# Half of the weight rotations moved behind the out-projection, with time-step sums, own statistics and LayerNorm re-ordered

## The chip, the cores and the metric

One Trainium2 chip; the kernel runs as one program on 8 cores. Each core computes its own 256 of the 2048 tokens and, for the state that reaches them, scans all tokens before them (a core with fewer tokens before its own works on masked zeros, so all cores do the same work). The metric is the device time of the slowest core in microseconds; less is better. Engines: TensorE (PE), VectorE (DVE), ScalarE (ACT), GpSimd (POOL), SyncE (SP, which issues most of the DMAs).

## The reference

```python
def attn(u, ...):                        # a state-space (Mamba-2 like) layer
    z, xBC, dt_raw = split(u @ in_proj_w.T)
    x, B, C = split(silu(causal_conv(xBC) + conv_b))
    dt = softplus(dt_raw + dt_bias); A = -exp(A_log)
    y = chunked_scan(x, dt, A, B, C) + x * D     # chunks of 64, 64 heads of 16, state 128
    yg = y * silu(z)
    return (yg * rsqrt(mean(yg * yg) + EPS) * norm_weight) @ out_proj_w.T
def ffn(x, ...):
    x = fwht(x * SU_ug) / SCALE                  # Walsh-Hadamard transform over 512
    x = silu(x @ W_gate.T * ...) * (x @ W_up.T * ...)
    x = fwht(x * SU_dp) / SCALE                  # over 2048
    return x @ W_down.T * (Wscale_dp * SCALE)
x = L0_attn_u                                    # (1, 2048, 512), float32
x = x + attn(layernorm(x), ...)
x = x + ffn(layernorm(x), ...)
```

## The kernel before

All products that carry precision are done as three products of rounded parts (high x high, low x high, high x low); ACT makes a high part with a Copy, DVE or POOL makes the low part with a subtraction.

Two phases, each one block of five hand-written instruction streams (one for each engine, in order, joined by semaphores). `scan_phase`: the core's own 256 tokens are projected (`project_own`), then the gate z (`project_z`), then four blocks b = 0 to 3 of the tokens before them, of 512, 512, 512 and 256 tokens. Each block has ten projections in slots i = 0 to 9: slot 0 gives the time steps dt, slots 1 to 9 the nine tiles of B and x, which ACT takes from one of the two banks of PSUM `pj` (`evacuate`) and DVE convolves (`conv`, two tiles at a time, three taps each). What else runs in a block is written out by hand in each engine's loop and in the tables `ROT_AT`, `ROWS_AT`, `NORM_AT` and `AFTER_SUM`:

- the own scan of four chunks (`own_scan`, `diagonal`, `from_state`, ...) lies between the projections of block 0 and the first three of block 1;
- block b-1 is turned into rows (`rows`), weighted (`weigh`, DVE) and summed into the state (`add_rows`) in block b;
- `finish_dt` (DVE) ends the softplus of block b and writes `d_a`; `decay_sums` (PE) sums it over time in a `pj` bank after slot `AFTER_SUM[b]`; ACT takes the exponential (`suf_exp`, `decay_to_end`), which must be done before that bank is used again;
- `norm` (DVE), `root` (POOL), `apply` (ACT), `transpose_norm` (PE), `high_part` (ACT) and `low_part` (DVE) normalise and transpose the tokens of block b+1 (group g = b+2) at the slots of `NORM_AT`;
- the FFN's Walsh-Hadamard transform over the 2048 inner channels is moved partly onto `W_down`: `rotate` multiplies one of 16 tiles of `W_down` (128 x 512) by `tile_had`, ACT copies the result back (`take_rotated`), and SP stores it in a scratch tensor in HBM; all 16 rotations lie in blocks 1 to 3.

`out_phase`: `out_tile` runs the out-projection over eight channel tiles for two token halves (OT = 2) into `o_ps`; the gate's RMS factor is taken on the way (`n_ps`, POOL's power, `g_rs`); DVE adds the residual and takes the LayerNorm's statistics; POOL takes the root; DVE applies it; PE transposes into `f_xt_ps`, does the 512-wide Hadamard transform (`hr_ps`), and the FFN loop of 16 steps `gate_up`, `transform`, `down` follows, which reads the gate and up weights and the rotated `W_down` from HBM.

Of the kernel before, what the change touches and what calls it, by code (L numbers as in the profile page):

```python
# [16 lines left out]
ALU = mybir.AluOpType  # L17
# [46 lines left out]
AFTER_DT, AFTER_SUM = 2, (8, 7, 7, 8)  # L64
# [25 lines left out]
assert len(ROT_SLOTS) == NI  # L90
# [25 lines left out]
def build(nc, a, out, csd, csg, rotd):  # L116
    with ExitStack() as outer:
# [14 lines left out]
        had32 = sb("had32", [P, P])  # L132
        fv_in = outer.enter_context(nc.semaphore("ffn_vectors_in"))
        scan_phase(nc, a, ident, x1, y, z, spare, w_hi, w_lo, xt_hi, xt_lo, fv, had32, fv_in, csd, csg, rotd)
# [13 lines left out]
        out_phase(nc, a, ident, x1, y, z, spare, w_hi, w_lo, xt_hi, xt_lo, fv, had32, gu_raw, dn_raw, gu_in, dn_in,  # L148
                  load_gu, load_dn, out)
# [7 lines left out]
def scan_phase(nc, a, ident, x1, y, z, spare, w_hi, w_lo, xt_hi, xt_lo, fv, had32, fv_in, csd, csg, rotd):  # L157

    with ExitStack() as ctx:
# [85 lines left out]
        tile_had = sb("tile_hadamard", [P, P])  # L245
# [47 lines left out]
        csp_step, csp_ready, cs_written = sem("csp_step"), sem("csp_ready"), sem("cs_written")  # L293
# [35 lines left out]
        def xt_bank(g, k):  # L329

            return (t_ps, x_ps[:, 0:512], x_ps[:, 512:DI], s_ps)[k] if g < 2 else s_ps if g == 2 or g == 3 and k < 3 else t_ps
# [38 lines left out]
        def _(sp):  # L370
# [30 lines left out]
            sp.wait_ge(csp_ready, 1)  # L401
# [46 lines left out]
            for n in range(NI):  # L448
                store_rot(n)
                if 1 <= n and n + RRING - 1 < NI:  # L450
                    load_rot(n + RRING - 1)
                if n == 9:
                    sp.wait_ge(xnt_ps, KD * (NBK + 1))
                    ov = a["w_out"].rearrange("(t p) d -> p t d", p=P)
                    for i in range(2):
                        sp.dma_start(o_raw[:, i * 4:(i + 1) * 4], ov[:, i * 4:(i + 1) * 4]).then_inc(o_in, 16)
            sp.wait_ge(fv_in, 16)
            for i in range(RRING):
                sp.wait_ge(w_in[RRING + i], 16 * (1 + NI // RRING))

        @block.gpsimd
        def _(pool):
# [45 lines left out]
            def own_decays():  # L508
# [16 lines left out]
                nc.gpsimd.tensor_tensor(csp[:, 2, :], work[3][lo, :], csp[:, 1, :], ALU.subtract).then_inc(csp_ready, 1)  # L525
                pool.wait_ge(csp_ready, 1)
# [86 lines left out]
            for b in range(NBK):  # L613
                if b == 1:
                    last_times_cb(3)
                for i in range(NB):
# [27 lines left out]
                    if b == 1 and i == 7:  # L644
                        root(4)
                    if b == 2 and i % 2 == 1:
                        gate(i // 2)
                    if b == NBK - 1 and i < TI:
                        low_out(i)
# [7 lines left out]
        def _(act):  # L657
# [148 lines left out]

            SPLIT = C_B + 5
# [33 lines left out]
            for b in range(NBK):  # L841
# [4 lines left out]
                take_rotated(b, 0)  # L846
                if b == 0:
# [9 lines left out]
                for i in range(1, NB + 1):  # L857
                    if i == AFTER_SUM[b] + 1:
                        act.wait_ge(suf_ps, b + 1)
                        if b >= 2:  # L860
                            act.wait_ge(xw_done, SI0[b - 1])
                        if b >= 3:
                            act.wait_ge(decayed, b - 2)
                        nc.scalar.activation(ew[b % 2][:, 0:SUB[b] + 1, :].rearrange("p s h -> p (s h)"),
                                             sum_bank(b)[:, 0:(SUB[b] + 1) * NH], ACT.Exp).then_inc(suf_exp, 1)
# [6 lines left out]
                    if b == 1 and i == 9:  # L872
                        apply(4, 0)
                        apply(4, 1)
                    if i == 1 and b:
# [50 lines left out]
                    if b == NBK - 1 and i <= TI:  # L926
                        high_out(i - 1)
                    if b == NBK - 1 and i == 7:
                        silu(b, C_B, C_B + 3)
                    if i == 8 and 1 <= b < NBK - 1:  # L930
                        silu(b, C_B, SPLIT)
            b = NBK - 1
# [6 lines left out]
        def _(dve):  # L939
# [66 lines left out]
            def take_dt(b):  # L1006

                dve.wait_ge(dtt_ps, b + 1)
                if b == 0:
                    dve.wait_ge(csp_ready, 1)  # L1010
# [111 lines left out]
            norm(1)  # L1122
# [4 lines left out]
            nc.vector.scalar_tensor_tensor(w1, v, -1.0, v, ALU.mult, ALU.max).then_inc(o_nabs, 1)  # L1127
            dve.wait_ge(o_u, 1)
# [49 lines left out]
            finish_dt(0)  # L1178
# [3 lines left out]
            own_state(2)  # L1182
            conv(0, 3)
            times_dt(3)
            add_diagonal(2)
            weights_to_end(0)
# [3 lines left out]
            first_times_cb(3, 2)  # L1190
            dve.wait_ge(consts_in, 3 * 16)
# [8 lines left out]
            for b in range(1, NBK):  # L1200
# [6 lines left out]
                for i in range(2, NB + 1):  # L1207
                    if b == NBK - 1 and i == 7:
# [5 lines left out]
                    if b < NBK - 1 and i == 6:  # L1214
                        finish_dt(b)
# [11 lines left out]
                    if i == 7 and b == 1:  # L1227
                        norm(4)
                    if i == 9:
                        conv(b, 4)  # L1230
# [18 lines left out]
        def _(pe):  # L1249
            def transpose_norm(g, k):  # L1250
# [9 lines left out]
                if g == 3 and k < 3:  # L1260
                    pe.wait_ge(b_copied, k + 1)
                if g == 3 and k == 3:
                    pe.wait_ge(rot_done, sum(slot < (1, 8) for slot in ROT_SLOTS))
                if g == 4:
                    pe.wait_ge(rot_done, sum(slot < (2, 2 * (k + 1)) for slot in ROT_SLOTS))
# [4 lines left out]
            def rotate(b, i):  # L1270
# [8 lines left out]
                if b == 1 and i == 9:  # L1279
                    pe.wait_ge(xt_lo_done, KD * 4)  # L1280
                if b == 2:
                    pe.wait_ge(xt_lo_done, KD * 4 + min(i // 2, KD))
                if b == NBK - 1:
                    pe.wait_ge(xt_lo_done, KD * 5)
# [80 lines left out]
            def rows(b, s):  # L1365
# [5 lines left out]
                if b == 0 and s:  # L1371
# [11 lines left out]
                if last:  # L1383
                    pe.wait_ge(rot_done, NI)
# [222 lines left out]
def out_phase(nc, a, ident, x1, y, z, spare, w_hi, w_lo, xt_hi, xt_lo, fv, had32, gu_raw, dn_raw, gu_in, dn_in,  # L1607
              load_gu, load_dn, out):
# [5 lines left out]
    with ExitStack() as ctx:  # L1614
# [40 lines left out]
        ones_set, x1_in, squared = sem("ones_set"), sem("x1_in"), sem("squared")  # L1655
        hi_done, lo_done, sq_summed = sem("hi_done"), sem("lo_done"), sem("sq_summed")
        out_done, norm_ps, ms_done, g_rs_done, x1_done = sem("out_done"), sem("norm_ps"), sem("ms_done"), sem("g_rs_done"), sem("x1_done")
# [9 lines left out]
        root_step = sem("root_step")  # L1667
        block = ctx.enter_context(nc.Block())

        D_AHEAD = 2  # L1670
# [5 lines left out]
        def _(sp):  # L1676
            sp.dma_start(x1[:], a["u"][TOK0[NBK]:].rearrange("(t p) d -> p t d", p=P)).then_inc(x1_in, 16)
            for e in range(GU_RAW):
                load_gu(sp, e)
            for n in range(DN_RAW):  # L1680
# [14 lines left out]
            sp.wait_ge(stored, 16 * OT)  # L1695

        @block.gpsimd
        def _(pool):
# [22 lines left out]
            nc.gpsimd.tensor_tensor(g_rs[:], ms[:], neg_half[:], ALU.pow).then_inc(g_rs_done, 1)  # L1721

            pool.wait_ge(var_ready, OT)
            nc.gpsimd.tensor_scalar(ve[:], mv[:, :, 1], EPS, None, ALU.add).then_inc(root_step, 1)
            pool.wait_ge(root_step, 1)
            nc.gpsimd.tensor_tensor(rs[:], ve[:], neg_half[:], ALU.pow).then_inc(rs_ready, 1)
# [8 lines left out]
        def _(act):  # L1735
# [8 lines left out]
            def high_down(n):  # L1744
                if n == 0:

                    act.wait_ge(out_done, TI)
# [322 lines left out]
```

## Time and profile before

| what | value |
|---|---|
| runs | 399.45 and 400.18 us, median 399.82 |
| the profiled execution | 399.69 us, of which its slowest core's span is 397.9 us (cores 392.5 to 397.9) |
| busy, share of the span | PE 85%, DVE 66%, ACT 52%, POOL 36% |
| mean granted TensorE clock, by core | 0.941 to 0.954 of full speed |
| part of the span | start and own tokens to 60 us, blocks 0 to 3 to 270, last state and hand-over to 288, out-projection to 303, LayerNorm and small transform to 320, FFN loop to the end |

Times in the rows are microseconds from the start of the span of the slowest core (core 2) unless they say ns. "L1293" is a line of the kernel before.

### The profile page before, as it was taken

The numbers are of one execution on the slowest core, as the hardware profiler recorded it, in microseconds if no ns is written. First come the engines' busy times: TensorE is split into PE (matmuls) and PEld (weight loads), VectorE is DVE, ScalarE is ACT, GpSimd is POOL, SyncE is SP. The second block draws the span as 40 slices with busy tenths as digits, with TensorE's granted clock in tenths as the row PEclk, the third lists the DMA queues.
The fourth block names the chain that finished last, engine by engine and source line by source line (L and its number), as shares of the span: only waits on it lengthen the run. The fifth ranks groups of instructions, "written<-read, shape, count | busy, mean of one in ns | idle before, by whom it ended". The sixth has DMA issues, their size and how long they took to land. (4 is left out here: it accounts for less than half of the span.)

```text
span 397.9 us, 5835 instructions; the slowest of 8 cores (392.5 to 397.9 us)
## 1 busy us (share of the span) xinstructions
PE 336.2 (85%) x2044; PEld 271.9 (68%) x2044; DVE 263.2 (66%) x449; ACT 205.5 (52%) x384; POOL 141.9 (36%) x180
## 2 busy tenths in 40 slices
PE   0667989998969969999998989968494699999994
PEld 0667866686847837776775777655373689999993
DVE  2389993597997767884689776684664447444424
ACT  1356657971705764367532765372142266566631
POOL 3567231354631400131252245231203047655540
PEclk9989998999989989999999999986979599999999
DMA  6997111000005100313220570000085125743101
GB/s 167 305 302 147 50 25 57 7 5 2 7 0 181 59 2 26 107 53 105 68 76 17 148 275 28 28 26 0 3 252 196 53 81 171 227 160 124 63 0 53
DMA packets 22788, 36.38 MB, mean 91 GB/s; under 512 B 4840, under 2 KB 6120, under 8 KB 22760
## 3 DMA queue, kind: packets, MB, share of 16 engines
q1 hardware_dynamic: 20888, 34.68, 27.2%
q0 software_dynamic: 1872, 1.34, 2.3%
q8 instruction: 16, 0.26, 0.3%
q14 instruction: 12, 0.10, 0.1%
HBM read 31.89 MB, written 4.92 MB: 92 GB/s over the span
## 5 line engine op out<-in xcount | busy, mean ns | idle before, releaser
L1293 PE MATMUL pj<-xt_hi,w_hi 128*128 128x512 f32 (+4 forms) x204 | 82.9, 406 | 10.5 <-DVE dt_work L1125 4.5
L1295 PE MATMUL pj<-xt_hi,w_lo 128*128 128x512 f32 (+4 forms) x204 | 73.1, 358 | 0.0
L1294 PE MATMUL pj<-xt_lo,w_hi 128*128 128x512 f32 (+4 forms) x204 | 72.7, 357 | 0.0
L1293 PEld LDWEIGHTS pj<-xt_hi,w_hi 128*128 128x128 f32 (+1 forms) x204 | 39.8, 195 | 21.7 <-issue 15.1
L976 DVE SCALAR_TENSOR_TENSOR even_blocks<-raw,scan_vectors,even_blocks 128x256 f32<-128x256 f32 (+1 forms) x84 | 51.3, 675 | 1.6 <-ACT even_blocks L711 1.4
L1294 PEld LDWEIGHTS pj<-xt_lo,w_hi 128*128 128x128 f32 (+1 forms) x204 | 39.7, 194 | 9.0 <-issue 4.6
L1295 PEld LDWEIGHTS pj<-xt_hi,w_lo 128*128 128x128 f32 (+1 forms) x204 | 39.3, 193 | 6.0 <-issue 0.4
L710 ACT ACTIVATE raw<-pj 128x512 f32<-128x512 f32 (+1 forms) x36 | 19.6, 544 | 44.2 <-PE pj L1295 44.2
L976 DVE SCALAR_TENSOR_TENSOR odd_blocks<-raw,scan_vectors,odd_blocks 128x512 f32<-128x512 f32 x54 | 40.9, 817 | 0.4 <-ACT odd_blocks L711 0.2
L1941 PE MATMUL gu_ps<-xt_hi,gu_w_hi 128*128 128x256 f32 x128 | 36.3, 283 | 0.9 <-DVE xt_lo L1865 0.9
L1943 PE MATMUL gu_ps<-xt_hi,gu_w_lo 128*128 128x256 f32 x128 | 36.2, 283 | 0.0
L1942 PE MATMUL gu_ps<-xt_lo,gu_w_hi 128*128 128x256 f32 x128 | 36.2, 283 | 0.0
L506 POOL COPY halo<-raw 128x3 f32<-128x3 f32 x27 | 7.8, 288 | 73.1 <-ACT odd_blocks L711 40.5
L1707 POOL TENSOR_TENSOR gu_w_lo<-gu_w_raw,gu_w_hi 128x512 fp32r<-128x512 f32 x16 | 21.3, 1333 | 34.0 <-ACT gu_w_hi L1742 34.0
L1405 PE MATMUL st_ps<-x_weighted,b_rows 128*128 128x512 f32 x56 | 28.8, 643 | 4.4 <-issue 3.3
L1051 DVE TENSOR_TENSOR x_weighted<-x_ps,decay_to_end 128x1024 f32<-128x1024 f32 x13 | 15.9, 1224 | 18.9 <-PE x_ps L1391 18.8
L1874 DVE SCALAR_TENSOR_TENSOR z<-gu_ps,ffn_vectors,z 128x256 f32<-128x256 f32 x16 | 7.8, 484 | 30.2 <-ACT z L1788 30.2
L1941 PEld LDWEIGHTS gu_ps<-xt_hi,gu_w_hi 128*128 128x128 f32 x128 | 24.5, 192 | 1.7 <-DVE xt_lo L1865 1.1
L1942 PEld LDWEIGHTS gu_ps<-xt_lo,gu_w_hi 128*128 128x128 f32 x128 | 24.5, 192 | 0.5
L1943 PEld LDWEIGHTS gu_ps<-xt_hi,gu_w_lo 128*128 128x128 f32 x128 | 24.5, 192 | 0.0
L500 POOL COPY raw<-halo 128x3 f32<-128x3 f32 x36 | 14.4, 404 | 24.5 <-DVE odd_blocks L976 13.1
L1713 POOL TENSOR_TENSOR w_lo<-dn_w_raw,w_hi 128x512 fp32r<-128x512 f32 x16 | 21.2, 1327 | 4.6 <-ACT w_hi L1751 4.6
(254 smaller groups left out, 775.1 us busy)
## 6 DMA issues: line engine op xcount, KB each, us to landing
rotated<-in_w_down SPq DMA_DIRECT2D x16, 256.0 KB, 2.8
rotated_dram<-rotated SPq DMA_DIRECT2D x16, 256.0 KB, 2.0
gu_w_raw<-in_w_gate SPq DMA_DIRECT2D x16, 256.0 KB, 3.4
gu_w_raw<-in_w_up SPq DMA_DIRECT2D x16, 256.0 KB, 3.8
dn_w_raw<-rotated_dram SPq DMA_DIRECT2D x16, 256.0 KB, 2.6
u_tiles<-in_u SPq DMA_DIRECT2D x3, 1024.0 KB, 14.6
odd_blocks<-in_w_in SPq DMA_DIRECT2D x10, 256.0 KB, 10.8
u_tiles<-in_w_out SPq DMA_DIRECT2D x2, 1024.0 KB, 8.3
```

Source lines behind the costliest of these rows:

```text
L710: nc.scalar.activation(raw[:, ci % NSL, HALO:HALO + size], src[:, 0:size], ACT.Copy)
L976: ins = nc.vector.scalar_tensor_tensor(acc, raw[:, ci % NSL, k:k + size], cw[:, t, k:k + 1], acc, ALU.mult, ALU.add)
L1051: nc.vector.tensor_tensor(heads(xw[n % 2]), heads(src[:]), ew[b % 2][:, 1 + s, :].unsqueeze(2).broadcast_to([P, NH, HD]), ALU.mult).then_i ...
L1293: nc.tensor.matmul(dst, hi_w[:, k, 0:m], hi[:, k], start=(k == 0), stop=False)
L1294: nc.tensor.matmul(dst, hi_w[:, k, 0:m], lo[:, k], start=False, stop=False)
L1295: ins = nc.tensor.matmul(dst, lo_w[:, k, 0:m], hi[:, k], start=False, stop=(k == KD - 1))
L1405: ins = nc.tensor.matmul(st_mem[:, h * 512:(h + 1) * 512], b_rows[n % 2][:], xw[n % 2][:, h * 512:(h + 1) * 512], start=(s == 0), stop=(s ...
L1707: nc.gpsimd.tensor_tensor(wgu_lo[:, r, 1], gu_raw[:, e % GU_RAW, 1], r32(wgu_hi[:, r, 1]), ALU.subtract).then_inc(u_lo, 1)
L1713: nc.gpsimd.tensor_tensor(wd_lo[:, n % DRING], dn_raw[:, n % DN_RAW], r32(wd_hi[:, n % DRING]), ALU.subtract)\
L1941: nc.tensor.matmul(dst, wgu_hi[:, r, half, k, :], xh_hi[:, k, :], start=(k == 0), stop=False)
L1942: nc.tensor.matmul(dst, wgu_hi[:, r, half, k, :], xh_lo[:, k, :], start=False, stop=False)
L1943: ins = nc.tensor.matmul(dst, wgu_lo[:, r, half, k, :], xh_hi[:, k, :], start=False, stop=(k == KD - 1))
```

## The change

- `AFTER_SUM` goes from (8, 7, 7, 8) to (9, 9, 9, 8): in the blocks of 512, PE's time-step sums follow the last projection; ACT's exponential of them (`exp_sums`) follows the block's last slot. DVE's `finish_dt` moves behind the convolution of slot 6 in blocks 1 and 2 and behind `own_state(2)` in block 0; `weights_to_end(0)` moves back too.
- ACT's second Silu over a finished block moves ahead of the next block's first evacuation (blocks 2 and 3). The LayerNorm of group 3 is applied in two pairs behind `copy_b(0)` and `full_parts` instead of in one piece ahead of them; `NORM_AT` is shifted by one or so; the out-projection's high and low weights are made one slot later.
- Near the start DVE takes the own time steps from PSUM before, not after, the statistics `norm(1)` ("own statistics later").
- `ROT_AT` keeps 8 rotations in the scan. The other 8 tiles of `W_down` are loaded into the free memory `spare` late in block 3, rotated in `out_phase` between the out-projection and the Hadamard transform (`late_rotate`, `take_late`), stored, and only then are the rotated tiles read back.
- The out-projection's last four channel tiles run for token half 0 first, then for half 1; DVE, POOL and PE handle the LayerNorm by halves. POOL's first low weights of the FFN wait until both halves are normalised.

```diff
-AFTER_DT, AFTER_SUM = 2, (8, 7, 7, 8)
+AFTER_DT, AFTER_SUM = 2, (9, 9, 9, 8)
-ROT_AT = {1: (4, 5, 6, 7, 9), 2: (0, 1, 3, 5, 7, 9), 3: (0, 1, 3, 5, 7)}
+ROT_AT = {1: (5, 9), 2: (1, 4, 9), 3: (1, 3, 5)}
-NORM_AT = {(1, 3): 0, (1, 5): 1, (1, 7): 2, (1, 8): 3} | {(2, 2 * k + 2): k for k in range(4)}
+NORM_AT = {(1, 4): 0, (1, 5): 1, (1, 7): 2, (1, 8): 3, (2, 3): 0, (2, 5): 1, (2, 7): 2, (2, 8): 3}
...
+            sp.wait_ge(x_rows, SI0[NBK - 1])
+            for n in range(LATE):
+                sp.dma_start(spare[:, n, :], wd[:, EARLY + n, :]).then_inc(late_in, 16)
...
-                    if b == 1 and i == 2:
-                        for t in range(4):
-                            apply(3, t)
-                    if i == 1 and b:
+                    if i == 1 and b == 1:
                         silu(b - 1, SPLIT + 1, NR - 1)
...
+                    if b == 1 and i in (2, 3):
+                        apply(3, 2 * i - 4)
+                        apply(3, 2 * i - 3)
-                    if b == NBK - 1 and i <= TI:
-                        high_out(i - 1)
+                    if b == NBK - 1 and i >= 2:
+                        high_out(i - 2)
+                if AFTER_SUM[b] == NB:
+                    exp_sums(b)
...
-            norm(1)
             v, w1, w2, w3, w4 = (t[:] for t in work)
             dve.wait_ge(proj_ps, 1)
             nc.vector.tensor_scalar(v, pj[0][:, CONV:OC], dtb[:, 0:1], None, ALU.add).then_inc(dt_taken, 1)
             dve.wait_ge(dt_taken, 1)
             nc.vector.scalar_tensor_tensor(w1, v, -1.0, v, ALU.mult, ALU.max).then_inc(o_nabs, 1)
+            norm(1)
...
-                    if b == NBK - 1 and i == 7:
+                    if i == 7:
                         finish_dt(b)
...
@@ out_phase: SP
             for e in range(GU_RAW):
                 load_gu(sp, e)
+            sp.wait_ge(late_in, 16 * LATE)
+            for n in range(LATE):
+                sp.wait_ge(late_done, n + 1)
+                sp.dma_start(ro[:, EARLY + n, :], spare[:, n, :]).then_inc(stored, 16)
+            sp.wait_ge(stored, 16 * LATE)
             for n in range(DN_RAW):
                 load_dn(sp, n)
@@ out_phase: PE
+            for i in range(OT):
+                for t in range(TI - YR, TI):
...
+                    ins = out_half(t, i)
+                ins.then_inc(out_done, 1)
+            pe.wait_ge(late_in, 16 * LATE)
+            late_rotate(0)
+            transpose_half(0)
+            for n in range(1, FIRST):
+                late_rotate(n)
+            transpose_half(1)
+            for n in range(FIRST, LATE):
+                late_rotate(n)
```

## Rows read from the trace of the kernel before

**Rows 1.** Block 3: us, busy PE, PEld, DVE, ACT, POOL (instructions), clock, DMA, GB/s.

```profile
234.00:270.00 36.00, 28.50 (x162) 21.88 (x160) 27.52 (x52) 21.78 (x41) 14.60 (x15) 0.95 0.13 45
```

**Rows 2.** Timeline, PE, block 1: start, us, line, operation, count, idle before with releaser.

```profile
151.32 1.02 PE L1287 MATMUL t_ps<-rotated,tile_hadamard 128*128 128x512 f32 x2
...
152.41 0.40 PE L1294 MATMUL pj<-xt_lo,w_hi 128*128 128x512 f32 x1
...
154.95 1.88 PE L1405 MATMUL st_ps<-x_weighted,b_rows 128*128 128x512 f32 x4
```

**Rows 3.** Timeline, PE and DVE, own projections.

```profile
23.84 0.53 PE L1293 MATMUL pj<-xt_hi,w_hi 128*128 128x260 f32 x1 [4.51 <-DVE dt_work L1125]
...
23.24 0.45 DVE L1125 TENSOR_SCALAR dt_work<-pj,scan_vectors 128x256 f32<-128x256 f32 x1
...
24.63 0.29 DVE L1001 TENSOR_SCALAR dt_work<-dt_work 128x256 f32<-128x256 f32 x1 [0.48 <-ACT dt_work L819]
```

**Rows 4.** Timeline, PE and DVE, end of block 0.

```profile
114.60 0.81 PE L1360 MATMUL pj<-d_a,later 128*128 128x320 f32 x2 [3.66 <-DVE d_a L1031]
...
123.61 0.58 PE L1293 MATMUL pj<-xt_hi,w_hi 128*64 128x512 f32 x1
...
117.39 4.19 DVE L976 SCALAR_TENSOR_TENSOR odd_blocks<-raw,scan_vectors,odd_blocks 128x512 f32<-128x512 f32 x6
...
123.62 1.39 DVE L1079 TENSOR_TENSOR x<-x_ps,x_weighted 64x512 f32<-64x512 f32 x2 [2.04 <-ACT x_weighted L758]
```

**Rows 5.** Timeline, PE, DVE and ACT, start of block 1.

```profile
135.66 1.10 PE L1490 MATMUL t_ps<-even_blocks,x 128*32 128x64 f32 x64
...
143.95 3.34 PE L1405 MATMUL st_ps<-x_weighted,b_rows 128*128 128x512 f32 x4 [3.30 <-issue]
...
134.43 0.66 DVE L1093 TENSOR_TENSOR rotated<-t_ps,rotated 128x512 f32<-128x512 f32 x1
...
138.74 2.93 ACT L672 ACTIVATE u_tiles<-u_tiles,minus_mean_rstd,rstd 128x512 f32<-128x512 f32 x4 [2.09 <-POOL minus_mean_rstd L486]
```

**Rows 6.** Timeline, DVE, PE and ACT, blocks 1 and 2.

```profile
161.88 1.23 DVE L1051 TENSOR_TENSOR x_weighted<-x_ps,decay_to_end 128x1024 f32<-128x1024 f32 x1 [1.52 <-PE x_ps L1391]
...
170.75 0.68 DVE L961 TENSOR_TENSOR xt_lo<-s_ps,xt_hi 128x512 fp32r<-128x512 f32 x1
...
216.28 0.81 PE L1360 MATMUL pj<-d_a,later 128*128 128x320 f32 x2 [1.76 <-DVE d_a L1031]
...
175.06 1.28 ACT L728 ACT_TABLE_LOAD   x1
```

**Rows 7.** Timeline, PE, end of block 3.

```profile
270.52 0.48 PE L1389 MATMUL s_ps<-ident,even_blocks 128*128 128x128 f32 x1 [3.60 <-ACT even_blocks L728]
```

**Rows 8.** Timeline, out-projection's end to FFN's start; one DVE row from the start.

```profile
302.60 1.41 DVE L1836 SCALAR_TENSOR_TENSOR x<-dn_ps,gate_rs,x 128x512 f32<-128x512 f32 x2 [4.59 <-PE dn_ps L1900]
...
306.56 2.88 DVE L1847 TENSOR_SCALAR y<-x,f_mv,f_rs 128x512 f32<-128x512 f32 x2 [1.15 <-POOL f_rs L1726]
...
305.81 0.71 POOL L1726 TENSOR_TENSOR f_rs<-f_var_eps,f_neg_half 128x2 f32<-128x2 f32 x1
...
11.46 1.46 DVE L957 TENSOR_SCALAR u_tiles<-u_tiles,mean_var,rstd 128x512 f32<-128x512 f32 x3 [1.11 <-POOL rstd L482]
...
309.50 1.97 PE L1916 MATMUL f_xt_ps<-ident,y 128*128 128x128 f32 x8 [6.94 <-DVE y L1847]
...
313.40 0.55 PE L1928 MATMUL hr_ps<-xt_hi,had 128*128 128x256 f32 x1 [1.93 <-DVE xt_lo L1860]
...
317.52 0.28 PE L1929 MATMUL hr_ps<-xt_lo,had 128*128 128x256 f32 x1
...
320.23 0.39 PE L1941 MATMUL gu_ps<-xt_hi,gu_w_hi 128*128 128x256 f32 x1 [0.93 <-DVE xt_lo L1865]
```

**Rows 9.** Page, part 6: transfers, queue, count, KB each, us from issue to landing.

```profile
rotated_dram<-rotated SPq DMA_DIRECT2D x16, 256.0 KB, 2.0
...
dn_w_raw<-rotated_dram SPq DMA_DIRECT2D x16, 256.0 KB, 2.6
```

More of the change, by code:

```diff
@@ L1182, in _ @@
             own_state(2)
+            finish_dt(0)
             conv(0, 3)
@@ L1249, in _, with norm_slot @@
         def _(pe):
+            def norm_slot(g, k):
+                return next(slot for slot in NORM_AT if slot[0] == g - 2 and NORM_AT[slot] == k)
             def transpose_norm(g, k):
@@ L1259, in transpose_norm @@
                     pe.wait_ge(sm_done, k + 1 if k < 3 else NCH - 1)
-                if g == 3 and k < 3:
+                if g == 3 and k in (1, 2):
                     pe.wait_ge(b_copied, k + 1)
[L1262 to L1265, printed above, removed]
+                if g == 3 and k == 0:
+                    pe.wait_ge(y_done, NCH)
+                if g >= 3:
+                    pe.wait_ge(rot_done, sum(slot < norm_slot(g, k) for slot in ROT_SLOTS))
                 for i in range(NORM[g]):
@@ L1278, in rotate @@
                     pe.wait_ge(rot_done, n)
[L1279 to L1282, printed above, removed]
+                pe.wait_ge(xt_lo_done, KD * 3 + sum(slot <= (b, i) for slot in NORM_AT))
                 if b == NBK - 1:
-                    pe.wait_ge(xt_lo_done, KD * 5)
                     if i >= 2:
@@ L1766, in _, with take_late @@
             high_weights(1)
+            def take_late(n):
+                act.wait_ge(late_ps, n + 1)
+                nc.scalar.activation(spare[:, n, :], late_bank(n)[:], ACT.Copy).then_inc(late_done, 1)
+            for n in range(FIRST):
+                take_late(n)
             for k in range(KD):
@@ L1915, in _, with transpose_half @@
+                hi, lo = yg_hi[:, t % YR, tok], yg_lo[:, t % YR, tok]
+                nc.tensor.matmul(o_ps[i][:], hi, wo_hi, start=(t == 0), stop=False)
+                nc.tensor.matmul(o_ps[i][:], hi, wo_lo, start=False, stop=False)
+                return nc.tensor.matmul(o_ps[i][:], lo, wo_hi, start=False, stop=(t == TI - 1))
+            def transpose_half(i):
+                pe.wait_ge(xn_done, i + 1)
+                for k in range(KD):
                     c0 = k % 2 * OWN + i * P
                     ins = nc.tensor.transpose(xt_ps[k // 2][:, c0:c0 + P], xn[:, i, k * P:(k + 1) * P], ident[:])
-                if k % 2:
-                    ins.then_inc(xnt_ps, 1)
+                    if i == OT - 1 and k % 2:
+                        ins.then_inc(xnt_ps, 1)
@@ new lines, in _ @@
+            for t in range(TI - YR):
+                for i in range(OT):
+                    ins = out_half(t, i)
+                ins.then_inc(out_done, 1)
+            for i in range(OT):
+                for t in range(TI - YR, TI):
+                    if i == 0 and t == TI - 1:
+                        pe.wait_ge(ones_set, 2)
+                        pe.wait_ge(sq_summed, TI)
+                        for h in range(OT):
+                            ins = nc.tensor.matmul(n_ps[:, h:h + 1], sqa[:, h * P:(h + 1) * P], ones[:], start=True, stop=True)
+                        ins.then_inc(norm_ps, 1)
+                    ins = out_half(t, i)
+                ins.then_inc(out_done, 1)
@@ new lines, in late_rotate @@
+            def late_rotate(n):
+                if n >= 2:
+                    pe.wait_ge(late_done, n - 1)
+                nc.tensor.matmul(late_bank(n)[:], tile_had[:], spare[:, n, :], start=True, stop=True).then_inc(late_ps, 1)
+            pe.wait_ge(late_in, 16 * LATE)
[4 more added lines that the diff above has]
+            transpose_half(1)
+            for n in range(FIRST, LATE):
+                late_rotate(n)
```

151 lines of the change are left out of this document (73 added, 78 removed).

## Prediction

> **What bounds the kernel now.** I read the page first, for shares and stages: PE is busy for 85% of the span, so its idle time and its extra work are what an edit can win. Then PE's waits, then the timeline of PE around each wait, with the other engines in the same stretch. In the timeline, look at the brackets: they name the few places where PE stands. They are 4.51 us among the own projections [rows 3], 3.66 before block 0's sums [rows 4], 3.30 before the first state sum [rows 5], 1.76 before block 2's sums [rows 6], 3.60 at the scan's end [rows 7], and 6.94 and 1.93 around the LayerNorm's transposes [rows 8]. Between them blocks 0 to 2 are bound by PE. Block 3 is not: PE works 28.50 of 36 us and DVE 27.52, each waiting for the other in turn [rows 1].
>
> **Unit costs.** From 152.41 to 154.95 lie eleven matmuls, 0.23 us each, so a projection of 512 columns is 2.77 us. From the rotation's start at 151.32 to 152.41 lie a rotation and one such matmul: a rotation costs PE 0.86 us at full clock [rows 2]. Four state matmuls are 1.7 us at full clock and took nearly twice that after the stall, at half clock (1.2 GHz) [rows 2, 5].
>
> **Start: -1.4 us.** DVE takes the time steps at 23.24, behind statistics that waited for tokens, and PE's bank stays full meanwhile [rows 3]. With the order turned, PE's 4.51 us wait goes. But from here to the end of the own convolutions DVE runs almost without a break and PE is later held by it. DVE itself starts its softplus at 24.63 instead of after the statistics at 23.24, so it wins 1.4 us; that is what reaches the next stage. Bounds: 0 (another input is late) and -4.5 (the whole wait).
>
> **Block 0's end to the first state sum: -7.3 us.** PE stood from 110.94 (114.60 less 3.66) and reached block 1 at 123.61, 9.0 us of work later, about 1.4 of it because the first seven matmuls of projection 9 ran at the half clock that followed the stall (estimate: 7 x 0.20) [rows 4]. Moved behind projection 9, the sums are wanted 7.6 - 1.7 = 5.9 us after 110.94, at 116.8. When is d_a there? DVE does the same instructions up to the convolution of 117.39, only with finish_dt last, so d_a comes at about 117.4 [rows 4]: 0.6 us of stall, block 1 begins at 119.1 instead of 123.6. What is late next: PE wants the last diagonal 12.05 us into block 1 (123.61 to 135.66), at 131.1, but that waits for DVE's scaling, which ended at 135.1 [rows 4, 5]. DVE loses its 2.04 us wait at 123.62 because PE is earlier, so the scaling ends at 133.0 and PE stands 1.9. The 3.30 us before the state sum came from a chain: ACT applied four LayerNorm tiles, waiting for POOL, ahead of the small copy on which DVE's weighing hung [rows 5]. The copies now come first, so DVE weighs while PE is in projection 3; I take no stall there. Diagonal, rows and projection 3 are 5.0 us (135.66 to 143.95 less 3.30), so the state sum starts at 138.1 and, at full clock, ends at 139.9 against 147.2 [rows 5]. Bounds: -5 (half of the new waits double) and -9.8 (neither new wait).
>
> **Block 1: -1.6.** Three rotations go, 3 x 0.86 = 2.6. finish_dt now stands ahead of the low part of LayerNorm tile 2, on which PE's transposes of tile 3 wait. DVE needs 9.5 us from the weighing at 161.88 to the end of that low part at 171.4, in either order [rows 6]. PE, without rotations and sums, is there after two projections, a state sum, a set of rows and small transposes, about 8.6 (estimate from rows 2): +1.0. Bounds of this wait: 0 and 2.5.
>
> **Block 2: -2.7.** Again three rotations (-2.6) and the stall of 1.76 goes. The same transposes wait costs +1.2, and ACT's two LayerNorm tiles, now in slot 1, hold a bank for +0.5.
>
> **The exponential at the block's end.** ACT's order is now Silu, exponential, Silu at the end of blocks 1 and 2, which adds four table loads of 1.28 us [rows 6]. They lie on ACT, which waits for PE there; but PE's second projection of the next block needs the bank of the sums. Into block 2 a projection of 2.77 us covers the load and the exponential (0.4); into block 3 projection 0 has half the columns and covers 1.4 only: +0.9, as much as the rotation taken from that slot (-0.9). Net 0; bounds -0.9 and +2. The Trainium skill, ScalarE: Activation LUTs, "What ACT_TABLE_LOAD costs", puts a drain of about 1.4 us beside each load and so speaks against this edit. The trace does not show it: the activation behind the load begins as the load ends. By the page the wait into block 3 would be some 2.3 us and into block 2 about 1, some 2.4 us more in all.
>
> **Block 3 and its end: +0.6.** It is paced by DVE and by the alternation of rows and weighing, so the rotation taken from slot 7 gives nothing: PE waited for DVE behind it anyway. The last high weights (0.6 of ACT, estimate as for any copy of that size) now stand ahead of ACT's last Silus, for which PE waits 3.60 us already [rows 7]: +0.6. The late loads (8 x 256 KB) run while the DMA share is 0.13 [rows 1]: no cost; if they were late, PE would stand behind the out-projection.
>
> **LayerNorm and late rotations: -4.0.** The out-projection is as long as before and ends at 302.5. Half 0 is ready 2.8 us earlier (12 matmuls), at 299.7, but the gate's factor, whose sums stand behind the third of these tiles, is there at about 300.5. Statistics of two halves took DVE 302.60 to 305.81, 1.6 a half; POOL's power 0.7 a half; applying took 1.44 a half while POOL made low weights, and 0.49 in the row at 11.46, where POOL was idle [rows 8]. POOL now waits, so I take 0.49. Two halves in turn: 300.5 + 2 x (1.6 + 0.85 + 0.5) = 306.4 against 309.4. PE meanwhile: rotation 0 to 303.4, transposes, rotations 1 to 4 to 307.6, transposes of half 1 to 308.0; ACT's and DVE's four parts to 310.9; rotations 5 and 6 to 309.7; rotation 7 waits for ACT's copy of rotation 5, which stands behind the four high parts, and ends at 311.4. So the transform begins at 311.4, not 313.4: -2.0, with eight rotations (6.9 us) inside. It took 6.8 us until 320.23, most of it at the lower of the two clock levels: 0.55 for its first matmul, 0.28 at 317.52 [rows 8]; PE has no long idle before it now, so I take full clock throughout: 4.8 us, -2.0. Ends: +4 (rotations at half clock: 8 x 0.86 more, less what lies idle) and -5 (no wait of rotation 7).
>
> POOL's low weights and SP's reads of rotated tiles are queued behind this. The last store leaves at 312.0, lands 2.0 later, the read lands 2.6 after that [rows 9]: 317. ACT needs it ahead of the first Silu, when the first gate_up ends, at about 319: hidden with 2 us to spare. The FFN loop is unchanged.
>
> **Sum.** -1.4 - 7.3 - 1.6 - 2.7 + 0 + 0.6 - 4.0 = -16.4 against the profiled execution's 399.69 (span 397.9 and 1.8 around it; 0.1 under the median): **383.3 us**.
>
> **Rivals.** (a) DVE becomes the bound of blocks 0 to 2: it is busy for 66% of the span, more in these stages, and PE's waits there are on DVE already. Then the six rotations of blocks 1 and 2 (5.2) win nothing, and 1.4 more is lost in block 1: 389.9. For it: DVE paces the last diagonal. Against it: DVE still waits for rows in most slots, as at 161.88. (b) The gap does not hold the rotations: TensorE's clock falls to its lower level there. Eight rotations at 1.72 and transposes fill 15 us against 10.8: the stage costs +4 instead of -4: 391.3. Against it, PE has run since 288 without a stop. (c) The drain of the table loads shows: 385.7. (d) Slower: the read of the first rotated tile, behind the last store on SP's in-order queue, holds ACT and so the first Silu and the whole FFN loop. It costs nothing up to 2 us of lateness and decides from 2 + 16.4 = 18.4, that is when the trip of 4.6 takes over 23 us; at 32 it would give 383.3 + 32 - 4.6 - 2 = 408.7. For it: eight stores and three reads share one queue. Against it: each leaves only as its copy ends, and no row comes near. (e) The change does not do what it says: rotations and sums were in PE's free time, so only the LayerNorm's 4 us come: 395.7. Rows 2 speak against it: the next matmul starts 0.86 us later.
>
> **Chances.** Forecast 0.62; (a) 0.17; (b) 0.08; (c) 0.06; (d) 0.03; (e) 0.04. The bounds of the start (+1.4), of block 0's end (+2.3) and of the waits (+1.5, +2) seldom meet; the upper end is 390.5, which takes in (a) and (c), and the lower end 378.5 (no new waits in blocks 0 and 1, and -5 at the LayerNorm). Two per cent, about what a measurement of this kernel can tell from no change, is 391.8: faster than that 0.87, within 0.09, slower 0.04.
>
> **What would show it.** No wait of PE over 1 us before the sums of blocks 0 to 2; a new one of 1 to 2 us before the diagonal at the start of block 1, ended by DVE's scaling; about 1 us before transposes in slot 8; four more table loads; no idle stretch of 3 us between out-projection and FFN, and Hadamard matmuls at 0.28. I am wrong if DVE shows no waits for rows, if the rotations behind the out-projection stand at the lower clock, or if the first Silu waits for a transfer.

## The result and the profile after

The changed kernel takes 396.2 us on its slowest core (six executions from 394.98 to 397.28) against 400.2 for the kernel before: **ratio 0.9897, 95% interval 0.9877 to 0.9918**. That is 4.1 us faster; 16.4 were forecast, so the time lies above the predicted range. In many executions two or more cores ran at a lower granted clock than the rest of the chip (in the profiled one cores 0 and 1); these cores and executions are left out of every comparison here, and rows of the changed kernel are of core 2, whose span is 392.7 us against 397.9 [rows 1 to 9].

The first table to make is one of stages, so that the missing 12 us get a place. A stage begins with a matmul in PE's timeline (the first of projection 0 of a block, of the out-projection, of the transform, of gate_up) and ends where the next begins; the out-projection ends with its last matmul, the FFN loop with the start of the program's last instruction. Each number is a mean over the undisturbed cores, 2 to 7 for the first two columns and all eight for the others. "Mended" is the kernel of experiment 3, "best" that of experiment 10.

```
stage (us)                      before  changed  mended  best
start to first gate projection   42.67    41.07   41.43  41.58
gate projections                 17.65    17.66   17.68  17.68
block 0                          62.08    57.72   57.61  58.19
block 1, slots 0 to 3            23.59    20.70   20.12
block 1, slots 4 to 9            32.12    39.40   30.68
block 1                          55.71    60.10   50.80  51.18
block 2                          48.73    49.33   46.03  45.08
block 3 to the out-projection    59.52    60.52   61.55  56.00
out-projection                   13.94    13.46   14.02  13.62
LayerNorm to the transform       10.84     8.31    8.31   8.31
transform                         6.84     5.54    5.54   5.54
FFN loop                         77.64    77.62   77.63  77.65
```

Start, block 0 and the LayerNorm gained what they should, as means over cores. The second half of block 1 lost 7.3 us, and block 2 gained nothing.

PE's waits in the changed kernel, those that bear on the change: line, what it waited for, us in total, times, longest. The waits of 3.66 before block 0's sums and 3.30 before the first state sum [rows 4, 5] are gone. In their place stand three on DVE's low parts, xt_lo, with 4.3, 3.0 and 2.0.

```profile
PE pj L1370 <- DVE d_a L1044: 4.7, 2, 4.2
PE t_ps L1297 <- DVE xt_lo L974: 4.3, 1, 4.3
PE dn_ps L1931 <- DVE gated_lo L1844: 4.2, 1, 4.2
PE s_ps L1399 <- ACT even_blocks L734: 4.1, 1, 4.1
PE t_ps L1281 <- DVE xt_lo L974: 3.0, 1, 3.0
PE t_ps L1500 <- issue: 2.4, 2, 1.8
...
PE s_ps L1399 <- DVE xt_lo L974: 2.0, 1, 2.0
```

Their places in PE's timeline: sums of block 0, diagonal at the start of block 1, rotation in its slot 5, rows in its slot 8, transposes in slot 8 of block 2, sums of block 3. Behind the rotation the next matmuls take 1.42 and 0.63 us instead of 0.39, and the granted clock from 152 to 156 us is 0.50 of full: PE is back at the lower of its two levels (1.2 GHz).

```profile
116.40 0.81 PE L1370 MATMUL pj<-d_a,later 128*128 128x320 f32 x2 [0.51 <-DVE d_a L1044]
...
131.93 1.10 PE L1500 MATMUL t_ps<-even_blocks,x 128*32 128x64 f32 x64 [1.78 <-issue]
...
151.97 2.04 PE L1297 MATMUL t_ps<-rotated,tile_hadamard 128*128 128x512 f32 x2 [4.26 <-DVE xt_lo L974]
153.02 1.42 PE L1303 MATMUL pj<-xt_hi,w_hi 128*128 128x512 f32 x1
...
155.09 0.63 PE L1303 MATMUL pj<-xt_hi,w_hi 128*128 128x512 f32 x1
...
169.34 0.33 PE L1399 MATMUL s_ps<-ident,odd_blocks 128*128 128x128 f32 x1 [1.97 <-DVE xt_lo L974]
...
218.27 0.44 PE L1281 MATMUL t_ps<-ident,u_tiles 128*128 128x128 f32 x2 [2.98 <-DVE xt_lo L974]
...
262.73 1.01 PE L1370 MATMUL pj<-d_a,later 128*128 128x192 f32 x2 [4.19 <-DVE d_a L1044]
```

What DVE did meanwhile, in slots 4 and 5 of block 1: a convolution, the reciprocal and two products of the time step, and only then the low part for which PE's rotation waits.

```profile
144.13 4.06 DVE L989 SCALAR_TENSOR_TENSOR even_blocks<-raw,scan_vectors,even_blocks 128x512 f32<-128x512 f32 x6
148.10 0.29 DVE L1014 TENSOR_SCALAR dt_work<-dt_work 128x256 f32<-128x256 f32 x1
148.42 1.75 DVE L1015 RECIPROCAL dt_work<-dt_work 128x256 f32<-128x256 f32 x1
150.21 0.42 DVE L1016 TENSOR_TENSOR dt_work<-dt_work 128x256 f32<-128x256 f32 x1
150.67 0.43 DVE L1017 TENSOR_TENSOR dt_work<-dt_work 128x256 f32<-128x256 f32 x1
151.13 0.69 DVE L974 TENSOR_TENSOR xt_lo<-s_ps,xt_hi 128x512 fp32r<-128x512 f32 x1
```

The stretches of blocks 1, 2 and 3, then from the out-projection's end to the transform, and the transform (columns as in [rows 1], one more with the clock): in block 1 the granted clock is 0.94 of full; behind the out-projection it is 1.00.

```profile
118.16:177.47 59.31, 51.29 (x299) 38.28 (x298) 46.01 (x77) 31.95 (x44) 11.18 (x25) 0.94 0.12 40
177.47:226.81 49.34, 46.28 (x203) 33.38 (x201) 38.75 (x58) 27.27 (x40) 16.71 (x29) 0.97 0.21 71
226.81:270.00 43.19, 33.64 (x196) 26.39 (x194) 28.37 (x51) 26.17 (x47) 14.21 (x15) 0.92 0.27 85
301.20:309.50 8.30, 7.75 (x25) 3.15 (x23) 5.19 (x12) 5.42 (x11) 3.69 (x4) 1.00 0.42 158
309.50:315.04 5.54, 4.61 (x35) 3.98 (x33) 2.15 (x5) 2.65 (x7) 0.00 (x0) 1.00 0.55 195
```

ACT at the end of block 1, with two of the four new table loads: what stands behind a load begins as it ends (178.69 + 1.28 = 179.97; next start 179.99).

```profile
178.69 1.28 ACT L819 ACT_TABLE_LOAD   x1
179.99 0.44 ACT L819 ACTIVATE decay_to_end<-pj 128x320 f32<-128x320 f32 x1
...
181.45 1.28 ACT L734 ACT_TABLE_LOAD   x1
182.74 1.49 ACT L734 ACTIVATE even_blocks<-even_blocks 128x1536 f32<-128x1536 f32 x1
```

### The profile page after: what moved, and what is told of

The parts are those of the page before. It is cut to its first block and busy times, and to the rows that moved or that the text cites. A ratio compares the mean times of both kernels' runs of the same rounds, so it can differ in the third digit from the quotient of the medians.

```text
span 401.6 us, 5838 instructions; the slowest of 8 cores (389.8 to 401.6 us)
## 1 busy us (share of the span) xinstructions
PE 352.5 (88%) x2044; PEld 283.9 (71%) x2044; DVE 262.7 (65%) x451; ACT 211.4 (53%) x388; POOL 143.2 (36%) x180
## 5 line engine op out<-in xcount | busy, mean ns | idle before, releaser
L1303 PE MATMUL pj<-xt_hi,w_hi 128*128 128x512 f32 (+4 forms) x204 | 86.5, 424 | 9.7 <-ACT even_blocks L695 3.6
L1304 PE MATMUL pj<-xt_lo,w_hi 128*128 128x512 f32 (+4 forms) x204 | 77.1, 378 | 0.0
L1305 PE MATMUL pj<-xt_hi,w_lo 128*128 128x512 f32 (+4 forms) x204 | 77.0, 378 | 0.0
L1303 PEld LDWEIGHTS pj<-xt_hi,w_hi 128*128 128x128 f32 (+1 forms) x204 | 42.9, 210 | 21.1 <-issue 11.4
L1304 PEld LDWEIGHTS pj<-xt_lo,w_hi 128*128 128x128 f32 (+1 forms) x204 | 42.9, 210 | 8.7 <-issue 3.8
L1305 PEld LDWEIGHTS pj<-xt_hi,w_lo 128*128 128x128 f32 (+1 forms) x204 | 42.7, 209 | 6.3
L1727 POOL TENSOR_TENSOR gu_w_lo<-gu_w_raw,gu_w_hi 128x512 fp32r<-128x512 f32 x16 | 21.5, 1346 | 30.6 <-ACT gu_w_hi L1762 29.9
L1415 PE MATMUL st_ps<-x_weighted,b_rows 128*128 128x512 f32 x56 | 27.9, 624 | 1.3 <-DVE x_weighted L1064 1.0
L506 POOL COPY raw<-halo 128x3 f32<-128x3 f32 x36 | 15.3, 428 | 17.3 <-DVE odd_blocks L989 11.2
```

The source lines that it names most:

```text
L1303: nc.tensor.matmul(dst, hi_w[:, k, 0:m], hi[:, k], start=(k == 0), stop=False)
L1304: nc.tensor.matmul(dst, hi_w[:, k, 0:m], lo[:, k], start=False, stop=False)
L1305: ins = nc.tensor.matmul(dst, lo_w[:, k, 0:m], hi[:, k], start=False, stop=(k == KD - 1))
L1415: ins = nc.tensor.matmul(st_mem[:, h * 512:(h + 1) * 512], b_rows[n % 2][:], xw[n % 2][:, h * 512:(h + 1) * 512], start=(s == 0), stop=(s ...
L1727: nc.gpsimd.tensor_tensor(wgu_lo[:, r, 1], gu_raw[:, e % GU_RAW, 1], r32(wgu_hi[:, r, 1]), ALU.subtract).then_inc(u_lo, 1)
```

## The experiments

**1. The rotation's wait.** A part of the diff that is not among the lines shown above replaces the waits of `rotate` by a formula over slots:

```
-                if b == 1 and i == 9:
-                    pe.wait_ge(xt_lo_done, KD * 4)
-                if b == 2:
-                    pe.wait_ge(xt_lo_done, KD * 4 + min(i // 2, KD))
+                pe.wait_ge(xt_lo_done, KD * 3 + sum(slot <= (b, i) for slot in NORM_AT))
```

By it a rotation in a slot that also transposes a LayerNorm tile waits for that tile's low part. In the kernel before, the rotation in slot 5 of block 1 had no such wait. In slot 5 the tile (number 1) lies in another bank, s_ps; of the tiles transposed so far only tile 0 shares t_ps with the rotation. The edit against the changed kernel:

```
-                pe.wait_ge(xt_lo_done, KD * 3 + sum(slot <= (b, i) for slot in NORM_AT))
+                pe.wait_ge(xt_lo_done, KD * 3 + sum(slot < (b, i) for slot in NORM_AT))
```

> One wait of the changed kernel is made looser: the rotation in slot 5 of block 1 shares its bank t_ps with LayerNorm tile 0 alone, but waits for the low parts of tiles 0 and 1; it now waits for that of tile 0. Theory (the lost time of block 1 is a wait that was written into the rotation, behind DVE's convolution and reciprocal): PE's 4.25 us before that rotation and the lower clock behind it go, projection 5 to projection 6 falls from 10.48 to about 5.3 us, 0.7 comes back in slot 6 where the rows want the low part of tile 1, the whole is about 4.5 us shorter than the changed kernel (ratio to the kernel before about 0.979). Rival (DVE is the bound of block 1): the wait moves to slot 6 and 8, block 1 is at most 1 us shorter (ratio about 0.988).

Measured: the wait is gone, projection 5 to 6 is 5.46 us (10.48), slot 6 keeps a wait of 0.58 on the same low part, block 1 is 53.79 (60.10). The whole kernel's fastest execution is 388.07. That is 6.3 us of block 1 for one character, 1.8 more than expected; 1.0 of it lies in slot 6 (5.85, now 4.83), which had run its first matmuls at the lower clock. The rival, that DVE is the bound of block 1, falls.

**2. DVE's order in slot 7.**

```
-                    if i == 7:
+                    if i == 7 and b == NBK - 1:
                         finish_dt(b)
...
                         low_part(b + 2, NORM_AT[b, i])
+                    if i == 7 and b < NBK - 1:
+                        finish_dt(b)
```

> The changed kernel with DVE's order in slot 7 of blocks 1 and 2 turned: the low part of the LayerNorm tile ahead of the time step's last part. Theory (transposes of slot 8 wait for a low part that stands in DVE's queue behind 3.7 us of time-step work): the waits of 1.95 us in block 1 and 2.99 us in block 2 go and the lower clock behind them, some 1 us each: 5 to 7 us shorter than the changed kernel (ratio about 0.975). Rival (DVE is the bound): the time-step sums at the block's end wait as much longer, and the kernel is within 1 us of the changed one.

Measured: both waits are gone, block 1 is 56.17 (-3.9, of which slots 6 to 9 give 3.3) and block 2 46.03 (-3.3); fastest execution 389.44. The sums at the blocks' ends wait no longer than before. DVE had the same work in both orders, so it is not the bound.

**3. Both: the mended kernel.**

> Both edits on the changed kernel. Theory: they add, 9 to 11 us shorter than the changed kernel (ratio to the kernel before 0.962 to 0.967), block 1 about 52 and block 2 about 46 us from first to first projection. Rival (DVE is the bound of blocks 1 and 2): at most 2 us.

Measured: block 1 50.80, block 2 46.03; fastest execution 384.77, ratio about 0.961 (384.77 / 400.2; one execution stands behind it, so there is no interval). The edits nearly add: by the cores' mean spans they win 5.2 and 6.2 us alone and 10.7 together. Block 1 of the mended kernel on core 2, same columns as above: the clock is 1.00 for the whole block.

```profile
116.96:167.64 50.68, 48.34 (x300) 36.68 (x299) 44.91 (x75) 31.94 (x44) 11.32 (x24) 1.00 0.10 35
```

**4. The LayerNorm and the late rotations alone.** Everything in the scan as before, but eight rotations fewer:

```
-ROT_AT = {1: (4, 5, 6, 7, 9), 2: (0, 1, 3, 5, 7, 9), 3: (0, 1, 3, 5, 7)}
+ROT_AT = {1: (5, 9), 2: (1, 5, 9), 3: (1, 3, 5)}
```

> The LayerNorm and the late rotations alone: the kernel before with its own order of the scan, eight rotations (slots 5 and 9 of block 1; 1, 5 and 9 of block 2; 1, 3 and 5 of block 3), the other eight behind the out-projection, LayerNorm by halves. Theory (a rotation costs PE 0.86 us wherever PE is the bound): 3.8 to 4.3 us from the stage behind the scan, 2.6 each from blocks 1 and 2, nothing from block 3: 9 to 9.5 us shorter than the kernel before (ratio about 0.977), that is faster than the changed kernel. Rival (the rotations stood in PE's free time, or the waits of PE on DVE grow by as much): 4 us (0.990), as the changed kernel.

Measured: ratio 0.9798, interval 0.9708 to 0.9887, about 8 us. The stages behind the scan give 3.8, block 2 gives 2.6 as expected, block 1 only 1.5 (54.21): two of its three removed rotations won 0.45 us each, the one in slot 6 nothing. Block 3 lost 0.3. So this part alone beats the whole change by about 4 us (3.5 by the cores' mean spans): the new order of the scan, as written, lost what it should have won.

**5. Block 3's sums behind its last projection too** (on the mended kernel: `AFTER_SUM = 2, (9, 9, 9, 9)`).

> The mended kernel (both edits of e3_both) with block 3's time-step sums behind its last projection too. Theory (block 3 waits 4.2 us for d_a with projection 9 queued behind the sums): projection 9 starts 4 us earlier, its evacuation, DVE's last convolution and ACT's last Silus follow, and the rows at the scan's end start 2.5 to 3.3 us earlier; whole 2.5 to 3.3 us shorter than e3_both. Rival (the tail is a chain of ACT table loads, exponential between two Silus, behind the same d_a): the rows start at most 0.5 us earlier.

Measured: block 3 to out-projection 58.70 (61.55), so 2.9 us, as expected. PE still waits 3.74 us for d_a, but the last projection no longer stands behind it.

**6. GpSimd beside DVE's time step** (on the mended kernel).

```
                     if b == NBK - 1 and i:
+                        if i == 6:
+                            pool.wait_ge(da_ready, NBK)
                         low_out(i - 1)
```

> The mended kernel with one wait more: in block 3 GpSimd makes the low weights of tiles 5 to 7 only once d_a is there. Theory (two VectorE instructions of the time step's last part, 2.04 us for three and 1.17 for one against 0.94 and 0.23 without GpSimd beside them, are held by GpSimd's subtractions): they take 0.94 and 0.23, d_a comes 2.0 us earlier, PE's wait before the sums of block 3 falls from 4.2 to 2.2 us, block 3 is about 2 us shorter. Rival (VectorE is late for a reason of its own): durations and wait stay, 0 us. Second rival (the subtractions only move onto the convolution behind d_a): the wait falls, the block's end does not.

The same DVE instructions in the mended kernel, and then here:

```profile
245.13 2.04 DVE L1008 SCALAR_TENSOR_TENSOR dt_work<-dt_work 128x128 f32<-128x128 f32 x3
247.21 0.29 DVE L1009 SCALAR_TENSOR_TENSOR dt_work<-dt_work 128x128 f32<-128x128 f32 x1
247.54 1.17 DVE L1010 TENSOR_SCALAR dt_work<-dt_work 128x128 f32<-128x128 f32 x1
```

```profile
245.36 0.94 DVE L1010 SCALAR_TENSOR_TENSOR dt_work<-dt_work 128x128 f32<-128x128 f32 x3
246.34 0.29 DVE L1011 SCALAR_TENSOR_TENSOR dt_work<-dt_work 128x128 f32<-128x128 f32 x1
246.67 0.23 DVE L1012 TENSOR_SCALAR dt_work<-dt_work 128x128 f32<-128x128 f32 x1
...
248.39 6.57 DVE L991 SCALAR_TENSOR_TENSOR even_blocks<-raw,scan_vectors,even_blocks 128x256 f32<-128x256 f32 x9
...
247.93 0.59 PE L1374 MATMUL pj<-d_a,later 128*128 128x192 f32 x2 [2.14 <-DVE d_a L1046]
```

Measured: the durations fall as expected, PE's wait from 4.18 to 2.14, block 3 to 58.41 (-3.1). The second rival is half right: the subtractions do move onto the convolution, whose nine instructions now take 6.57 us, but the block's end comes earlier all the same. Why it is 3.1 and not the 2 that the wait gives is not shown.

**7. Both on the mended kernel.**

> Both of these edits on the mended kernel: 3.5 to 5 us shorter than e3_both in block 3, slowest core of an undisturbed execution about 380.5 us, ratio to the kernel before about 0.952. Rival (ACT's last Silus and their table loads bound the tail): no more than the better of the two alone.

Measured: four executions from 380.25 to 382.58, ratio 0.9537 (0.9480 to 0.9595), but block 3 is 58.42, no better than either alone. The rival is right that they don't add, though its reason is wrong: ACT, behind its table load, waits another 1.94 us (core 3) for DVE's last convolutions. These are nine instructions in 6.54 us, and GpSimd's three subtractions now lie on them; experiment 9 takes them away.

**8. The out-projection's weights one slot earlier,** as in the kernel before (on the mended kernel: `low_out(i)` for `i < TI`, `high_out(i - 1)` for `i <= TI`).

> The mended kernel with the out-projection's weights made one slot earlier in block 3, as in the kernel before. Theory (the last high weights stand ahead of ACT's last Silus): the scan's end is 0.6 us earlier, nothing else changes. Rival (GpSimd's low weights decide, by where they meet VectorE's time-step work): block 3 changes by another amount, 1 to 2 us in either direction, with VectorE's durations in slot 7.

Measured: block 3 is 61.53 against 61.55. The stretch from projection 9 on is 0.6 shorter (23.63 against 24.20), as expected, and slot 2 is 0.5 longer (3.53 against 3.01): both theories miss, what the end wins slot 2 gives back. DVE's durations are 2.05 and 1.17, as without this edit.

**9. GpSimd's last three low weights behind the decay of the state** (on kernel 7).

```
-                        if i == 6:
-                            pool.wait_ge(da_ready, NBK)
...
             decay_state(NBK - 1)
+            for t in range(5, TI):
+                low_out(t)
```

> The kernel of e7_sum9_pool with GpSimd's last three low weights moved on from d_a to behind the decay of the state, so that they meet neither the time step's last part nor the last two convolutions. Theory (GpSimd's subtraction holds VectorE's SBUF instructions): the last nine convolution instructions of block 3 fall from 6.54 to about 3.8 us, the rows at the scan's end start 2.5 to 2.8 us earlier, block 3 falls from 58.4 to about 55.7, the kernel by as much. Rival (another wait is next, ACT's two table loads and Silus): under 1 us. Second rival: the subtractions now hold VectorE's weighing, 1.22 us each, and half of it is given back.

DVE's last nine convolution instructions and its two weighings, then GpSimd's three subtractions:

```profile
250.50 3.89 DVE L991 SCALAR_TENSOR_TENSOR even_blocks<-raw,scan_vectors,even_blocks 128x256 f32<-128x256 f32 x9
...
257.35 1.23 DVE L1066 TENSOR_TENSOR x_weighted<-pj,decay_to_end 128x1024 f32<-128x1024 f32 x1 [1.62 <-PE pj L1405]
258.83 1.23 DVE L1066 TENSOR_TENSOR x_weighted<-x_ps,decay_to_end 128x1024 f32<-128x1024 f32 x1 [0.25 <-PE x_ps L1405]
```

```profile
257.70 3.72 POOL L612 TENSOR_TENSOR w_lo<-u_tiles,w_hi 128x512 fp32r<-128x512 f32 x3
```

Measured: 3.89 us instead of 6.54; block 3 55.56 (-2.9); ratio 0.9434 (0.9348 to 0.9519). The weighings, which read PSUM, take 1.23 right beside the subtractions: the second rival falls too.

**10. GpSimd's fourth gate product one slot later in block 2** (on kernel 9: slots 1, 3, 5, 8 instead of 1, 3, 5, 7).

> e9_low_last with GpSimd's fourth gate product moved from slot 7 to slot 8 of block 2, away from VectorE's time-step part (there one instruction of 0.43 us took 1.40). Theory: that instruction takes 0.43, the wait of 1.26 us before the state sum of slot 8 falls to about 0.3, block 2 from 46.0 to about 45.1. Rival: the product holds the convolution in slot 9 instead and the sums or block 3's start come as late as before: no change.

Measured: DVE's 1.40 is 0.42, PE's wait before the state sum 0.29 (1.27), block 2 45.08 (46.04), as expected. Block 3 is 56.00 (55.56), so half is given back there. Executions of 378.87 and 378.96 (kernel 9: 378.36 and 379.30), ratio 0.9436 (0.9355 to 0.9516): the whole kernel is not measurably faster than kernel 9. Both are some 21 us under the kernel before and 17 under the changed one.

**11. The own statistics back ahead of the own time step** (on kernel 7).

> e7_sum9_pool with the own statistics back ahead of the own time step, as in the kernel before. Theory (the order wins what VectorE wins by starting its softplus 1.4 us earlier): the stage to the first gate projection is 1.4 us longer over the mean of eight cores (41.5 to about 42.9). Rival (another input is late at the start): no longer, 41.5.

Measured: the stage to the first gate projection is 43.28 (six cores) against 41.50, 1.8 longer, and PE again waits 4.39 us for dt_work. Between cores the stage differs by 3 us, so this run alone can't tell 1.4 from 1.8. All the traces together can: the three kernels with the old order (the kernel before, experiment 4 and this one) need 43.0 us as a mean of 22 cores, the ten with the new order 41.5 as a mean of 76, so the order is worth about 1.5 us.

## Why the prediction was wrong

By its own terms, with what the stages show (means over the undisturbed cores, as in the first table):

```
term                                 forecast  measured  mended
start                                   -1.4     -1.6     -1.2
block 0's end to first state sum        -7.3     -7.3     -7.9
block 1, the rest                       -1.6     +7.3     -1.4
block 2, with the exponentials          -2.7     +0.6     -2.7
block 3 and its end                     +0.6     +1.0     +2.0
out-projection                           0       -0.5     +0.1
LayerNorm and late rotations            -4.0     -3.8     -3.8
sum                                    -16.4     -4.3    -14.9
```

(The second row is block 0 and slots 0 to 3 of block 1: -4.36 and -2.89.)

**The step that failed is "Block 1: -1.6"**, which measured +7.3. It said "three rotations go" and took nothing for the one that stayed in slot 5. The change gives that rotation a new wait: the low part of the LayerNorm tile transposed in the same slot, which stands on DVE behind a convolution (4.06) and the time step's reciprocal part (3.0). PE stood 4.26 us there. The prediction named a new wait in slot 8 alone; it never asked which other waits the diff adds, and what is queued ahead of what they wait for. One run settles it: with the wait at the tile that really shares the bank, 6.3 us return (experiment 1).

**The wait in slot 8 was mis-sized**: +1.0 and +1.2 forecast, 2.0 and 3.0 measured, the second beyond its bound of 2.5. Two things were missed. Of the 3.0 in block 2, 0.95 is one DVE instruction held by GpSimd's gate product (1.37 instead of 0.42). And a stall can have a second price, which the prediction counted where a stall goes (1.4 us behind block 0's) but not where one comes: after 4.26 idle us the matmuls took 0.63 instead of 0.39, at half the clock, and slots 5 and 6 together cost 6.0 us (16.3, and 10.3 in experiment 1). In slot 8 it was smaller: without the wait of 3.0 block 2 took 3.3 less, and without that of 2.0 slots 6 to 9 of block 1 took 3.3 less (21.1 for 24.4), of which 0.6 lies in slot 6, ahead of the wait.

**Rotations at 0.86 each** held in block 2 (2.6 for three in experiment 4), not in block 1 (1.5), which the prediction called bound by PE. Without the rotations PE waits there for DVE, 0.41 us before the rows in slot 6 and 0.13 before the sums in slot 7; that is half of the missing 1.1, and the rest is not shown. Rival (e) is right for 1.1 of 2.6 there.

**The mended kernel comes near two terms in part by luck.** Its block 1 reaches -1.4 for -1.6, but the forecast was 2.6 for rotations less 1.0 for a wait, and this kernel has no such wait: too much was expected of the rotations. Its block 2 reaches -2.7 for -2.7 though the wait of 1.2 is gone here too; in its place PE waits 1.27 us before a state sum, because GpSimd's gate product holds a DVE instruction (experiment 10), which the prediction did not have.

**Right:** block 0's end (a stall of 0.51 before the sums, 1.78 before the diagonal where 1.9 was worked out, no stall before the state sum), the start (experiment 11), the table loads to 0.5 us, and the LayerNorm (-3.8 for -4.0). That block 0's end is right to a tenth is chance: it is a mean of unlike cores. Behind the same stall of 1.8 us core 2 kept its clock (1.00; diagonal 1.10 us, slots 0 to 3 of block 1 19.9 us), and core 4 lost it (0.57 from 128 to 132 us; 1.84 and 21.5). There are four more table loads, as forecast. Into block 2 they are hidden. Into block 3 PE waits 1.06 us for the exponential, where 0.9 was forecast; slots 0 and 1 there are together 0.5 longer, with a rotation fewer, where 0 was forecast. Inside the LayerNorm's term the parts were off: the transform starts 2.5 us earlier, not 2.0, since rotation 7 waits 0.48 only, and takes 5.54 us, not 4.8, though the clock is full as forecast: 0.93 of it is the wait ahead of gate_up that stood there before [rows 8] and that the 4.8 left out. The trace does not bear out rival (c): where the input is there, the activation behind a load starts 0.01 to 0.02 us after the load's end. Nor does it show the drain that the Trainium skill, ScalarE: Activation LUTs, "What ACT_TABLE_LOAD costs", puts beside a load. Rival (b) falls with the clock of 1.00 behind the out-projection, rival (d) with the FFN loop, 77.62 us for 77.64: ACT waits 0.2 us for the first rotated tile.

**Rival (a), DVE as the bound, falls**: DVE is busy for 44.91 of the mended block's 50.68 us, and yet PE runs 48.34 of them. A wait for the wrong tile in slot 5 and the order of its queue in slot 8 cost the time, not the amount of its work, though the small waits above show that DVE is not far behind PE there. A rival "a new wait, with too much queued ahead of what ends it" was missing, and it is what happened.

**Block 3** was +1.0 for +0.6, for other reasons than forecast. The last high weights do lengthen the wait at the scan's end, from 3.6 to 4.1 us, but experiment 8 shows that this is no net cost. What grew is PE's wait for d_a before the block's sums, from 2.3 us, not in the prediction's list of waits, to 4.2. With the rotation of slot 7 gone, ACT's copies come earlier, and GpSimd's subtractions with them, onto DVE's time step: they cost two instruction groups 1.1 and 0.9 us, where the trace of before had one such meeting (1.27 instead of 0.29). The kernel of experiment 4, which makes these weights in the old slots, shows the same two (2.04 and 1.17), so the second meeting comes with the rotations that are gone and not with the shift by a slot; that it is the rotation of slot 7 is argued from the timeline, not tested.

With both waits mended the sum is -14.9 and the time 384.8, inside the range given. The large gains were where the map had them; what failed was the list of new waits, and the sum comes this near only because the errors named above partly cancel.

## What to carry to other kernels

Make two lists from a diff, what goes and which waits come, and for each new wait write down the queue ahead of the instruction that ends it; a wait written as a formula over slots has to be worked out slot by slot and compared with the buffer that it protects. When an engine other than the bound makes inputs for it, put what the bound needs first, and only then judge whether that engine is too slow. Where two engines share a path to memory, move the work that nobody waits for (low weights, products for a later block) off the stretches in which the other is on the way to the end.

## What the runs showed of the hardware

A GpSimd subtraction that reads and writes SBUF stops DVE's SBUF instructions until it ends: it holds them rather than slowing them. One TENSOR_SCALAR takes 1.17 us instead of 0.23, three SCALAR_TENSOR_TENSOR 2.04 instead of 0.94, nine of them 6.54 instead of 3.89 under three subtractions. In the changed kernel's rows below the held instruction starts at 260.53 and ends at 261.70, just behind the subtraction's end at 261.61.

```profile
260.53 1.17 DVE L1010 TENSOR_SCALAR dt_work<-dt_work 128x128 f32<-128x128 f32 x1
```

```profile
260.25 1.36 POOL L612 TENSOR_TENSOR w_lo<-u_tiles,w_hi 128x512 fp32r<-128x512 f32 x1 [0.89 <-ACT w_hi L811]
```

DVE's weighing, with one input in PSUM, is untouched beside them (1.23). By the Trainium skill, SBUF — State Buffer, "SBUF: two separate sides", the port pair that VectorE and GpSimd share is an exclusive lock: where VectorE uses a two-port mode or has two inputs in SBUF, whichever engine starts first keeps the pair for its whole instruction, and the other is blocked. The trace agrees, to 0.1 us. Taking such meetings away gave 3.1 us (experiment 6), 2.9 (9) and 1.0 (10, half of it given back in the next block); the trace shows them only as instructions that take longer than their like.
